# Spreading the second layer's row terms through DRAM instead of TensorE, with other landing places, first loads and place of the last norm

### Which function is being tuned?

```python
def L0(X, A, W_fc, b_fc, w_att, b_att):
    H = X @ W_fc + b_fc
    scores = (H @ w_att[:d])[:, None] + (H @ w_att[d:])[None, :] + b_att
    alpha = softmax(where(A > 0, scores, -1e9), axis=1)
    return alpha @ H

def L1(x, adj, W, a):
    h = x @ W
    e = (h @ a[:D, 0])[:, None] + (h @ a[D:, 0])[None, :]
    e = where(e > 0, e, 0.01 * e)
    attention = softmax(where(adj > 0, e, -1e12), axis=1)
    return elu(attention @ h)

x = layernorm(x + L0(x, adj, W_fc, b_fc, w_att, b_att))
x = layernorm(x + L1(x, adj, W, a))
```

### What does the change do?

- The row terms are turned with one transpose for each of two batches (24 and 8 tiles), put through the exponential as [tiles, 128], written to a DRAM tensor and read back broadcast to all partitions: by three reads in SyncE's queue, behind the adjacency. `spread_sources` and `grow_out` are gone.
- The landing places in `store` are cut in another way: whole rows, halves of two rows, and quarters of four.
- The two weight loads go from SyncE's queue to ScalarE's.
- The last group's norm, shifts and the second batch's exponentials come some tiles later, so 12 tiles instead of 10 are written out ahead of VectorE's loop.

```diff
@@ -52,35 +52,45 @@
 BANK_OF = (4, 0, 1, 2, 3, 5, 6, 7)
 FLAG_PAIR = PAIRS - 4
 EARLY = 6
-PLAIN = 5
+PLAIN = 6
 WARM = 6
 FIRST = 3
 
 
-SLOTS = 20
+def places():
+
+
+    rows = [(t, 1, 0, QUARTERS) for t in range(TILES - 2 * GROUP, TILES)]
+    rest = []
+    for first in (TILES - 2 * GROUP, TILES - GROUP):
+        rest += [(first, 2, 2, 2), (first + 2, 2, 2, 2), (first, GROUP, 1, 1), (first, GROUP, 3, 1)]
+    return rows + rest
+
+
+PLACES = places()
+SLOTS = 4 + len(PLACES)
 
 
 def slot_units(s):
-
 
     if s < 4:
         return {(s, c) for c in range(QUARTERS)}
-    if s < 12:
-        return {(TILES + s - 4, c) for c in range(QUARTERS)}
-    g, c = divmod(s - 12, QUARTERS)
-    return {(TILES + GROUP * g + t, c) for t in range(GROUP)}
-
-
-def slot_open(s, k):
+    first, tiles, quarter, quarters = PLACES[s - 4]
+    return {(TILES + t, c) for t in range(first, first + tiles) for c in range(quarter, quarter + quarters)}
+
+
+def slot_open(s, k, t):
 
 
     if s < 4:
         return True
-    if s < 12:
-        return k // QUARTERS < GROUPS - 2 + (s - 4) // GROUP
-    g, c = divmod(s - 12, QUARTERS)
-    first = QUARTERS * (GROUPS - 2 + g)
-    return first <= k <= first + c and k < STEPS - 1
+    first, _, quarter, quarters = PLACES[s - 4]
+    filled = k - QUARTERS * (first // GROUP)
+    if quarters == QUARTERS:
+        return filled <= 0
+    if quarter == 3:
+        return filled == 3 and (k < STEPS - 1 or t < 2)
+    return 1 <= filled <= quarter
 
 
 def pieces():
@@ -89,7 +99,7 @@
     out, last = [], {}
     for k in range(STEPS):
         for t in range(GROUP):
-            held = {s: max(last.get(u, -1) for u in slot_units(s)) for s in range(SLOTS) if slot_open(s, k)}
+            held = {s: max(last.get(u, -1) for u in slot_units(s)) for s in range(SLOTS) if slot_open(s, k, t)}
             s = min(held, key=lambda s: (held[s], s))
             for u in slot_units(s):
                 last[u] = len(out)
@@ -115,6 +125,7 @@
             return at(name, shape, dt, offset)
 
         banks = ctx.enter_context(nc.psum_tensor("banks", [P, 8, BANK], F32))
+        grow_rows = nc.dram_tensor("grow_rows", (TILES, P), F32).ap()
         store_at = top[0]
         store = sb("store", [P, TILES, N], U8)
         x_sb = sb("x_sb", [P, TILES, D], F32)
@@ -137,6 +148,7 @@
         held = sb("held", [P, TILES, 2], F32)
         fac, low, nlow = (sb(n, [P, TILES], F32) for n in ("fac", "low", "nlow"))
         eps, minus_half = sb("eps", [P, GROUP], F32), sb("minus_half", [P, GROUP], F32)
+        grow_T = sb("grow_T", [P, P], F32)
         minus1, one = sb("minus1", [P, 1], F32), sb("one", [P, 1], F32)
         row_mean, b_att_sb = sb("row_mean", [P, 1], F32), sb("b_att_sb", [P, 1], F32)
         a_cols = sb("a_cols", [P, 5], F32)
@@ -191,15 +203,16 @@
             s = plan[i][2]
             if s < 4:
                 return adj_sb[:, s, :]
-            if s < 12:
-                return store[:, TILES - 8 + s - 4, :].bitcast(I32)
-            g, c = divmod(s - 12, QUARTERS)
-            first = TILES - 8 + GROUP * g
-            return store[:, first:first + GROUP, c * QW:(c + 1) * QW].bitcast(I32)
+            first, tiles, quarter, quarters = PLACES[s - 4]
+            if tiles == 1:
+                return store[:, first, :].bitcast(I32)
+            return store[:, first:first + tiles, quarter * QW:(quarter + quarters) * QW].bitcast(I32)
 
         def shaped(i, ap):
 
-            return ap if plan[i][2] < 12 else ap.rearrange("p (a j) -> p a j", a=GROUP)
+            s = plan[i][2]
+            tiles = 1 if s < 4 else PLACES[s - 4][1]
+            return ap if tiles == 1 else ap.rearrange("p (a j) -> p a j", a=tiles)
 
         turned = banks[:, 0:4, :].rearrange("p b c -> p (b c)").bitcast(BF16).rearrange(
             "p (s t q l) -> p s t q l", s=2, t=GROUP, q=4)
@@ -222,7 +235,7 @@
         x_landed = [sem(f"x_landed{g}") for g in range(4)]
         zeros_ready = sem("zeros_ready")
         w_landed, a_landed, bias_landed = sem("w_landed"), sem("a_landed"), sem("bias_landed")
-        adj_landed = [sem(f"adj_landed{s}") for s in range(SLOTS)]
+        adj_landed = {s: sem(f"adj_landed{s}") for s in sorted({p[2] for p in plan})}
         ident_ready, ident16_ready, consts_ready, pool_step, warm_ready = (sem(n) for n in (
             "ident_ready", "ident16_ready", "consts_ready", "pool_step", "warm_ready"))
         prep_step, w0_ready, w1sd_ready, w_made, back_ready, dconst_ready, w_turned, wT_ready, wa_done = (sem(n) for n in (
@@ -238,7 +251,8 @@
             "dots_ready", "shift1_ready", "normed", "x1_summed", "dots_out"))
         held_ready, low_ready, fac_ready, nlow_ready, bad_ready, bad_step = (sem(n) for n in (
             "held_ready", "low_ready", "fac_ready", "nlow_ready", "bad_ready", "bad_step"))
-        bad_summed, flag_ready, spread, grown = (sem(n) for n in ("bad_summed", "flag_ready", "spread", "grown"))
+        bad_summed, flag_ready, sources_turned, grown, rows_out, spread = (sem(n) for n in (
+            "bad_summed", "flag_ready", "sources_turned", "grown", "rows_out", "spread"))
         sums_act, sums_dve, feats_ready, excess_ready, weights_ready, used = (sem(n) for n in (
             "sums_act", "sums_dve", "feats_ready", "excess_ready", "weights_ready", "used"))
         acc_done, projected, linv_ready, exp_ready, elu_ready, y_ready = (sem(n) for n in (
@@ -290,8 +304,14 @@
         def acc_of(g):
             return banks[:, BANK_OF[g], :]
 
-        def spread_at(g):
-            return banks[:, (4, 6, 7, 4, 6)[g], :] if g < NB else acc_of(g)
+        def sources_ps(n):
+
+            return banks[0:batch(n).stop - batch(n).start, 7 if n == 0 else 5, 0:P]
+
+        def grow_row(first, end):
+
+            return grow_rows[GROUP * first:GROUP * end, :].rearrange("(o t) l -> o (t l)", o=1
+                                                                     ).to_broadcast([P, (end - first) * BANK])
 
         def slot(g):
 
@@ -324,9 +344,6 @@
 
         @block.sync
         def _(sp):
-            sp.dma_start(w0, w_fc).then_inc(w_landed, 16)
-            sp.dma_start(w1[:, 0:D], w_gat).then_inc(w_landed, 16)
-
             def load_x(g):
                 sp.dma_start(x_sb[:, 8 * g:8 * g + 8, :].rearrange("p (q b) f -> p q (b f)", b=2),
                              x_rows[:, 4 * g:4 * g + 4, :]).then_inc(x_landed[g], 16)
@@ -342,6 +359,16 @@
                 g, c = k // QUARTERS, k % QUARTERS
                 sp.dma_start(landing(i), shaped(i, adj_rows[2 * g + t // 2, t % 2, :, c * QW:(c + 1) * QW])
                              ).then_inc(adj_landed[s], 16)
+            sp.wait_ge(rows_out, 16)
+            sp.wait_ge(ring_used, 4 * (STEPS - 3))
+            sp.dma_start(grow_a[:, 0:PARTS[0][1] * BANK], grow_row(*PARTS[0])).then_inc(spread, 16)
+            sp.wait_ge(spread, 16)
+            sp.wait_ge(ring_used, 4 * (STEPS - 2))
+            sp.dma_start(grow_a[:, PARTS[1][0] * BANK:], grow_row(*PARTS[1])).then_inc(spread, 16)
+            sp.wait_ge(spread, 32)
+            sp.wait_ge(rows_out, 32)
+            sp.wait_ge(ring_used, 4 * STEPS)
+            sp.dma_start(grow_b[:, :], grow_row(NB, GROUPS)).then_inc(spread, 16)
             for g in range(NB):
                 sp.wait_ge(out_act, g + 1)
                 sp.dma_start(out_rows[:, 2 * g:2 * g + 2, :],
@@ -436,6 +463,8 @@
 
         @block.scalar
         def _(act):
+            act.dma_start(w0, w_fc).then_inc(w_landed, 16)
+            act.dma_start(w1[:, 0:D], w_gat).then_inc(w_landed, 16)
             act.dma_start(a_rows[0:2, :], w_att.rearrange("(s d) -> s d", s=2)).then_inc(a_landed, 16)
             act.dma_start(a_rows[2:4, :], a_gat.rearrange("(s d) o -> s (d o)", s=2)).then_inc(a_landed, 16)
             act.dma_start(a_rows[4:5, :], b_fc.rearrange("(o d) -> o d", o=1)).then_inc(a_landed, 16)
@@ -497,10 +526,15 @@
                 nc.scalar.activation(low[:, batch(n)], held[:, batch(n), 1], ACT.Exp, scale=0.01).then_inc(low_ready, 1)
                 nc.scalar.activation(fac[:, batch(n)], held[:, batch(n), 1], ACT.Exp, scale=0.99).then_inc(fac_ready, 1)
 
-            def grow_out(g):
-                act.wait_ge(spread, g + 1)
-                act.wait_ge(ring_used, 4 * (29 if g < 4 else 30 if g < NB else STEPS))
-                nc.scalar.activation(sums_of(g), spread_at(g), ACT.Exp, scale=0.99).then_inc(grown, 1)
+            def rows_away(n):
+
+                first, end = batch(n).start, batch(n).stop
+                act.wait_ge(sources_turned, n + 1)
+                if n == 1:
+                    act.wait_ge(rows_out, 16)
+                nc.scalar.activation(grow_T[0:end - first, :], sources_ps(n), ACT.Exp, scale=0.99).then_inc(grown, 1)
+                act.wait_ge(grown, n + 1)
+                act.dma_start(grow_rows[first:end, :], grow_T[0:end - first, :]).then_inc(rows_out, 16)
 
             def sums_off():
                 for g in (0, 2, 4):
@@ -536,7 +570,7 @@
 
```

(76 more changed lines are left out.)

### What does the profiler show before the change?

One profiled execution on the slowest core, in us unless ns is written; L12 is line 12 of the kernel. 1 busy time (PEld: TensorE's weight loads), 2 busy tenths in 40 slices (PEclk: granted clock), 3 DMA queues, 4 the chain that ended last, 5 costly groups with the idle time before them and its releaser, 6 DMA issues.

```text
span 431.3 us, 5526 instructions
## 1 busy us (share of the span) xinstructions
PE 410.6 (95%) x1817; PEld 254.5 (59%) x1817; DVE 337.6 (78%) x619; ACT 342.2 (79%) x436; POOL 61.6 (14%) x85
## 2 busy tenths in 40 slices
PE   7899999999999898999989999999999999999991
PEld 5787888788878686864444444444444444444440
DVE  2898898989889797887695767676767999899264
ACT  2788889889898878798697777878787998999165
POOL 1000020303021101040300000000000006545232
PEclk9999999999999999999999999999999999999997
DMA  7999999999999999400000000000000000000011
GB/s 264 396 406 410 408 408 408 410 407 409 408 410 398 393 366 386 165 2 0 0 0 1 2 0 0 0 0 2 0 0 2 0 0 2 26 24 24 24 49 53
DMA packets 26941, 71.82 MB, mean 167 GB/s; under 512 B 2329, under 2 KB 11807, under 8 KB 26911
## 3 DMA queue, kind: packets, MB, share of 16 engines
q1 hardware_dynamic: 26896, 71.44, 43.1%
q10 hardware_dynamic: 14, 0.00, 0.0%
HBM read 69.34 MB, written 2.10 MB: 166 GB/s over the span
## 4 chain that ended last, share of the span: by engine, by line
PE 77%; DMA 9%; DVE 6%; ACT 4%; issue 2%; POOL 1%; SPq 0%; POOLq 0%; DVEq 0%; ACTq 0%
PE banks L1145 27%; PE banks L1103 20%; PE banks L1158 19%; DMA store<-in_adj 6%; PE banks L1090 5%; DMA adj_sb<-in_adj 2%; DVE mask L712 2%; DVE ring L857 2%; PE banks L1118 1%; PE banks L1075 1%; PE banks L1179 1%; DMA x_sb<-in_x 1%; ACT x_sb L491 1%; ACT ring L523 1%; PE banks L1136 1%
## 5 line engine op out<-in xcount | busy, mean ns | idle before, releaser
L1145 PE MATMUL banks<-ring,feats_all 128*128 128x512 f32 x300 | 129.3, 592 | 1.2 <-DVE ring L857 1.2
L1103 PE MATMUL banks<-ring,feat 128*128 128x512 f32 x512 | 125.9, 397 | 0.5 <-ACT ring L479 0.4
L857 DVE SCALAR_TENSOR_TENSOR ring<-ring,store 128x1536 f32<-128x1536 f32 x65 | 94.4, 1492 | 40.5 <-ACT ring L523 40.2
L523 ACT ACTIVATE ring<-grow_a,minus,fac 128x1536 f32<-128x1536 f32 x64 | 92.8, 1453 | 23.7 <-PE banks L1145 22.2
L1103 PEld LDWEIGHTS banks<-ring,feat 128*128 128x128 f32 x512 | 93.5, 188 | 19.5 <-DVE feat L773 0.5
L1145 PEld LDWEIGHTS banks<-ring,feats_all 128*128 128x128 f32 x300 | 56.8, 190 | 72.8 <-issue 64.8
L1158 PE MATMUL banks<-deep_ring,feats_all 128*128 128x512 f32 x180 | 78.7, 593 | 0.0
L470 ACT COPY store<-banks 128x2048 uint16<-128x2048 uint16 x31 | 57.8, 1866 | 21.4 <-PE banks L1090 21.4
L479 ACT CAST ring<-store 128x1024 fp32r<-128x1024 uint8 x62 | 63.3, 1049 | 1.1 <-PE banks L1103 0.4
L1158 PEld LDWEIGHTS banks<-deep_ring,feats_all 128*128 128x128 f32 x180 | 33.6, 190 | 39.3 <-issue 38.7
L857 DVE SCALAR_TENSOR_TENSOR deep_ring<-deep_ring,store 128x1536 f32<-128x1536 f32 x30 | 51.1, 1746 | 4.7 <-ACT deep_ring L523 4.7
(11 more groups left out here) (150 smaller groups left out, 293.6 us busy)
## 6 DMA issues: line engine op xcount, KB each, us to landing
store<-in_adj SPq DMA_DIRECT2D x78, 512.0 KB, 12.6
adj_sb<-in_adj SPq DMA_DIRECT2D x50, 512.0 KB, 12.5
x_sb<-in_x SPq DMA_DIRECT2D x4, 512.0 KB, 7.5
out_x<-y SPq DMA_DIRECT2D x5, 256.0 KB, 2.1
out_x<-y SPq DMA_DIRECT2D x6, 128.0 KB, 2.0
store<-in_L_gnn_W_fc SPq DMA_DIRECT2D x1, 64.0 KB, 1.9
store<-in_L_gnn_W SPq DMA_DIRECT2D x1, 64.0 KB, 1.9
store<-in_L_gnn_b_fc ACTq DMA_DIRECT2D x2, 0.5 KB
```

What stands on the lines that cost most here:

```text
L523: nc.scalar.activation(to, source, ACT.Relu, bias=minus1[:, :], scale=fac[:, j:j + 1]).then_inc(excess_ready, 1)
L857: nc.vector.scalar_tensor_tensor(out=r, in0=r, scalar=1.0, in1=m, op0=ALU.add, op1=ALU.mult).then_inc(weights_ready, 1)
L1103: last = nc.tensor.matmul(acc[:, g % 2, :], feat[:, 2 * q + b, part, :], ring1[:, n, b * GROUP * P:(b + 1) * GROUP * P], start=(q == 0 and ...
L1145: ins = nc.tensor.matmul(acc_of(g), feats(j), ring[u][c][:, at_:at_ + BANK], start=j == 0, stop=last)
```

### How long did it take before?

| | |
|---|---|
| time, median of 3 runs | 432.0 us (431.87 to 432.43) |
| profiled execution | 433.12 us, span 431.3 us |
| TensorE (PE) busy | 410.6 us, 95% |
| VectorE (DVE) busy | 337.6 us, 78% |
| ScalarE (ACT) busy | 342.2 us, 79% |
| read from HBM | 69.34 MB |

### What was expected?

The prediction saw three limits: TensorE fed by loads in the first layer, a hand-over between engines, then TensorE back to back from about 222 us. Terms -1.2 -0.5 -1.2 -0.4 -1.2 = -4.5 us gave 427.5 us, range 424.0 to 431.3.

### What happened to the run time?

Change in run time: -0.78%.

| | before | after |
|---|---|---|
| time, median of 6 runs | 432.22 us (431.79 to 432.91) | 428.89 us (428.66 to 429.18) |
| ratio, 95% interval | | 0.9922 [0.991, 0.9935] |
| span of the profiled execution | 431.3 us | 427.0 us |
| TensorE busy | 410.6 us | 407.6 us |
| ScalarE busy | 342.2 us | 338.7 us |

The kernel became 3.3 us faster; 4.5 us had been forecast (427.5 us, range 424.0 to 431.3). One digit of the busy row of the kernel before is wrong above: in its profile TensorE's 23rd slice is a 9, not an 8.

What follows compares the result with a forecast made beforehand.

Steps and rivals of the forecast that it cites:

- The last twelve transposes: Just before the second layer's long run on TensorE: 1.31 us of transposes shrink to one of about 0.1 us, -1.2 us.
- The last norm: In the second layer: moving the norm two tiles later should end TensorE's one 1.2 us wait for the ring, -1.2 us.
- The hand-over: Between the layers, TensorE, ScalarE and VectorE taking turns: transposes and copies saved, about 1.1 us lost to rows_back's wait; -0.5 us net.
- The first loads: At the start: the x load, at 1.67 us behind two weight loads, gains from moving those to another queue, -0.4 us.
- The landing places: In the first layer's loads: finer landing places should fill part of the dip in the loads, -1.2 us.
- the dip in the loads: In the first layer: the page's GB/s row falling from 408 to 366 before the loads end; partly filled, -1.2 us.
- the round trip through DRAM: At the hand-over: row terms written near 175.3 us, read back near 183.5 us; no price but no margin.
- the case of 435 us: At the hand-over: the DRAM round trip takes 8 us more, holding up the first layer's last cast; slower 0.11.

### Why was the prediction right, and where its sizes were off?

The forecast was 427.5 us in place of 432.0, a sum of five terms (-1.2, -0.5, -1.2, -0.4, -1.2 us). The kernel took 428.89 us, 3.3 us less than before (ratio 0.9922 [0.991, 0.9935]).

**The main cause.** From the second layer's first tiles almost to the end TensorE works back to back but for one wait of 1.2 us, and the change took two things out of that run, that wait and twelve transposes. Between the second layer's first product and the first product of its second share TensorE took 141.01 us before and 138.34 us after. Putting the last norm back at its old place made that 139.80 us (1.46 more; the kernel took 429.83 us, 0.94 slower than after). Putting the transposes that spread the row terms back made it 139.54 us (1.20 more; 429.99 us, 1.10 slower). The two sum to 2.66 us, all of the 2.67 us that this stage lost. The rest of the gain, 0.89 us, came before the second layer; there single profiles of like kernels differ by up to half a microsecond (189.15 and 189.61 us for two that are the same up to that point).

**The last twelve transposes, forecast -1.2 us: right.** Of the 32 transposes that spread the row terms, the last twelve stood alone in front of 107 us of unbroken products, 1.31 us; the stage shows 1.20.

**The last norm, forecast -1.2 us: right.** The forecast was that the norm, two tiles later, would end TensorE's wait for VectorE's ring. ScalarE had waited 2.9 us for the last group's shifts, and TensorE 1.2 us for the ring in consequence; two tiles later the shifts are there in time. With the old place both waits came back at their old lengths.

**The hand-over, forecast -0.5 us net: nothing that the traces show.** This is the passage from the first layer to the second, about 175 to 190 us. The forecast was that the other transposes would be saved, and that a new wait would take most of that back: rows_back, in which TensorE turns a group's sums, until ScalarE has emptied bank 7 of the turned row terms. The wait was forecast at 1.1 us; it took 1.67, and 1.16 to 1.25 in three other profiles of kernels that keep this order. With TensorE's spreading put back the second layer started only 0.17 us later, and from the end of the sums in front of that rows_back to the second layer's first product TensorE took 16.53 us, against 16.38 before and 16.79 with the spreading put back. So the new way gained next to nothing there. With the rows sent one step earlier the wait was gone and the kernel took 427.90 us. Putting the turned rows into other columns of that bank, so that rows_back need not wait, was not tried: ScalarE would then read a bank that TensorE writes. The Trainium skill, "PSUM — Partial Sum Buffer", section "PSUM bank collisions raise a hardware error", asks for PSUM to be guarded by bank and quadrant, not by address; no run here shows what happens otherwise.

**The first loads, forecast -0.4 us: wrong in sign within the whole change.** The step said that the x loads, freed of the weights ahead of them, would let everything start earlier. They do start at 0.75 instead of 1.67 us, but the weights, now issued beside them on ScalarE's queue, land later: VectorE's first work on them begins at 6.26 instead of 3.10 us, and the last of the small loads behind them lands at 8.33 us. TensorE waits for that one and turns the first tiles of x at 8.64 instead of 5.73 us; its first sums start 2.8 us later. With the weight loads put back on SyncE's queue and the rest of the change kept, the kernel took 427.96 us, 0.9 less than after, with intervals that touch but no run in common (427.49 to 428.23 against 428.66 to 429.18 us); by the second layer's start in the profiles it is 0.52 us. By the times this is most of the forecast's miss: 0.4 gained was forecast, about 0.9 was lost, and the kernel took 1.4 us more than forecast. Made alone, the move still gave 0.5 us (431.74 us, 0.9989 [0.998, 0.9998]): with the early start TensorE runs into the loads and waits 5.3 us for masks, and the late start cut that to 2.0 us. What failed is the reading of the start as time gained or lost at the end: a lead or lag of 2.8 us at the start shrinks to about half a microsecond by the second layer.

**The landing places, forecast -1.2 us: right only with the early start.** From the traces of before and after one could have read 3.6 us, from 2.6 us behind at the fifth group to 1.0 us ahead at the end of the sums in front of the seventh's rows_back (173.08 against 174.12 us). That reading is wrong: with the first loads alone changed and the old places kept, TensorE also came from 3.2 us behind (133.50 against 130.29 us) to 0.5 us ahead (173.64 against 174.12 us). Between these two marks TensorE took 43.83 us before and 42.54 with the new places and the weight loads on SyncE's queue: 1.3 us, the size forecast. With the weight loads on ScalarE's queue it took 40.18 us with the new places, and with the old ones 40.14 when nothing else was changed and 41.00 when they were put back into the kernel after, whose times, 428.39 to 431.04 us, don't tell it from the kernel after. So, as far as these single profiles show, the places and the late start take out the same waits for loads, and in the whole change they don't add. Nor is the dip in the loads, from which the term was sized, a measure of lost time: with the first loads alone changed the rate from 145 to 160 us fell to 344 GB/s, from 381 before, while TensorE was busy 14.83 of the 15 us, up from 13.09.

**The risk, the round trip through DRAM.** The forecast had the first rows landed near 183.5 us, just when they were wanted; they were there at 183.03 us. ScalarE waited 1.03 us and TensorE not at all, so the case of 435 us did not come. The mechanism that the forecast feared did show in small: with the old landing places put back the first read took 5.5 us and TensorE waited 0.7 us for the cast held up behind it, and 0.5 us with the norm put back, where the write took 4.5 us and the read 4.2. By the fit in the Trainium skill, "DMA: Bandwidth & Descriptors", section "Anatomy of one DMA — SWDGE (gpsimd) path" (2.0 us and the bytes at 436 GB/s), 768 KB would take an estimated 3.8 us and 512 KB 3.2. Here, from SyncE's queue, they took 4.0 and 3.5, close to it, although 128 partitions read the same rows; the two slower first reads, 5.5 us and 6.3 with the rows sent a step earlier, are not covered by it.

**The sum.** The two terms of the second layer, -1.2 and -1.2, held (-1.46 and -1.20 in the stage; -0.94 and -1.10 in the times of the kernels that undo one of them). Hand-over, first loads and landing places, forecast at -2.1 us together, gave -0.89. Without the first loads the other four terms sum to -4.1 us, 427.9; the kernel with the weight loads on SyncE's queue took 427.96. That these agree to 0.1 us is in part luck: the hand-over gave less than its term and the norm more, and the interval of that kernel's ratio is 0.6 us wide to either side.

### What carries over to other kernels?

Work or a wait that is taken from the busiest engine in a stage where it otherwise runs back to back is gained in full, here 2.67 us; in a stage paced by loads, starting earlier or later by 2.8 us moved the end by about half a microsecond. When two traces show a lag at one place and a lead at another, don't credit the part of the change that acts in between: make the first part alone and see whether the lag heals by itself. Two parts that take out the same waits don't add, so undo each one in the finished kernel too: here one of them cost about 0.9 us. A buffer that is borrowed for a new purpose brings the wait of its next user; send its contents off at the first place where they are ready.

### What did the runs show of the hardware that was not expected?

The first small loads landed late when the weights went to ScalarE's queue. On SyncE's queue ahead of the x loads the two 64 KB weight loads landed 1.9 us after issue; on ScalarE's queue, issued while the 512 KB x loads were being issued on SyncE's, they took 3.5 and 5.0 us (2.9 and 4.2 with that move alone), and the smallest load, a single number issued behind them, 5.33 us. Before, that load went out on ScalarE's queue without the weights, also beside the x loads, at 1.88 us, and TensorE, which waits for it and the three small loads ahead of it, went on at 4.31 us. So the neighbours on the other queue alone don't explain it; queue and order changed together, and their shares are not shown. The 12 KB row terms, sent while the last adjacency loads ran, kept SyncE waiting for 4.0 us; for the 4 KB sent at 243.58 us, when no large transfer ran, SyncE could issue the read 1.3 us later.

Reading the same 6 KB of DRAM into each of 128 partitions at once took 4.0 us behind the adjacency, and 3.9 us in the middle of the second layer when no other large transfer ran; in other profiles the first of these reads took 4.0 to 6.3 us. A read of 768 KB from different rows was not run, so what re-reading costs is not shown.
